# Attention over the heads of a token: block diagonal K and V in quadrants of 32 tokens, in place of 128 x 128 score tiles with a mask

## What was changed

- K and Q are no longer turned by TensorE. VectorE transposes each in blocks of 32 x 32 (`k_turn`, and a transpose in `q_first`), so that a row holds one head dimension of one of 32 tokens' places, by quadrants of 32 partitions.
- K and V (high and low halves) are written by DMA into the diagonal blocks of two cleared tensors, `KX` and `VX`: four writes of 64 KB for each of K and V of a tile, in pieces of 64 B. Before, K went in pieces of 128 B and Q in pieces of 2 KB; V was not moved.
- Scores: 32 matmuls of 64 columns for a tile (16 of 128 columns before). The weighing: 32 of 64 columns, with V stationary. Scores and outputs share one PSUM tensor of two banks. TensorE does each in one piece for a tile, not in quarters.
- VectorE's mask (four of 128 x 512 for a tile) becomes two of 128 x 256, after two ScalarE copies of that size; the split of the weights into halves is one instruction of 128 x 512 on ScalarE and one on GpSimd for a tile, not four on each.
- GpSimd adds the squares of h (two additions for a pair of row blocks), where VectorE added first and GpSimd second.
- The residual comes by DMA from HBM, not by four ScalarE copies a group. One of the output's two VectorE transposes becomes an addition.

```diff
             def spread_k(s, i):
...
+                sp.wait_ge(klo_ready, 4 * s + i + 1)
+                wait_if_any(sp, sc_done, 4 * s + i)
+                for q in range(QUADS):
+                    rows = slice(32 * q, 32 * q + 32)
+                    sp.dma_start(KX[rows, :, 32 * q:32 * q + 32], K16[rows, i % 2]).then_inc(kx_in, 16)
...
+            def scores(s, i):
+
+                pe.wait_ge(kx_in, 64 * (4 * s + i + 1))
+                pe.wait_ge(qlo_ready, 4 * s + i + 1)
+                wait_if_any(pe, o2_ready, 4 * s + i)
+                for n in range(OCT):
+                    for r in range(2):
+                        last = pe.matmul(so_oct[:, n], KX[:, r * OCT + n],
+                                         Q16[:, OCT * (i % 2) + n].rearrange("p r c -> p (r c)"),
+                                         start=(r == 0), stop=(r == 1))
                 last.then_inc(sc_done, 1)
...
+            def weigh(s, i):
+                pe.wait_ge(vx_in, 64 * (4 * s + i + 1))
+                pe.wait_ge(alo_ready, 4 * s + i + 1)
+                for n in range(OCT):
+                    for r in range(2):
+                        last = pe.matmul(so_oct[:, n], VX[:, r * OCT + n],
+                                         a16[:, n].rearrange("p r c -> p (r c)"),
+                                         start=(r == 0), stop=(r == 1))
                 last.then_inc(av_done, 1)
...
+            def k_turn(s, i):
+
+                dve.wait_ge(kn_ready, 4 * s + i + 1)
+                wait_if_any(dve, klo_ready, 4 * s + i)
+                dve.transpose(kt.rearrange("p (n g u) -> p g n u", n=OCT, g=HEADS),
+                              kr.rearrange("p g (n u) -> p g n u", u=2)).then_inc(kt_ready, 1)
...
-            def mask(s, i, j):
-
-                n = 4 * i + j
-                dve.wait_ge(sc_done, 16 * s + n + 1)
-                wait_if_any(dve, alo_ready, 16 * s + max(n - 1, 0))
-                dve.tensor_tensor(af[:, j % 2].rearrange("p (m n) -> p m n", m=4), sc[:],
-                                  blocks[:].unsqueeze(1).broadcast_to([P, 4, P]),
-                                  ALU.mult).then_inc(af_ready, 1)
...
+            def attention(s, i):
+
+                dve.wait_ge(s1_ready, 2 * (4 * s + i + 1))
+                wait_if_any(dve, alo_ready, 4 * s + i)
+                for u in range(2):
+                    last = dve.scalar_tensor_tensor(out=af[:, :, u], in0=so_part[:, :, 0, u], scalar=own[:, u:u + 1],
+                                                    in1=s1[:, :, u], op0=ALU.mult, op1=ALU.add)
+                last.then_inc(af_ready, 1)
...
-            def h_squares(s, p):
-
-                dve.wait_ge(hsq_ready, 8 * s + p + 1)
-                wait_if_any(dve, hacc_ready, 7 * s + (0 if p < 2 else max(p - 2, 1)))
-                dve.tensor_tensor(hpart[:, p % 2], hsq[:, 0], hsq[:, 1], ALU.add).then_inc(hpart_ready, 1)
...
             def group(s, more):
                 for n in range(4):
...
                     k_first(s, n)
...
+                    if n:
+                        h_low(s, 2 * n - 1)
+                    if n >= 2:
+                        out_turn(s, n - 2)
                     k_sum(s, n)
...
                     q_first(s, n)
...
+                    if n >= 2:
+                        add_x(s, n - 2)
+                    k_turn(s, n)
                     v_first(s, n)
...
+                    if n:
+                        attention(s, n - 1)
+                    h_low(s, 2 * n)
```

More of the change, by code:

```diff
@@ L97, in layer_kernel @@
         minus_ident = sb("minus_ident", [P, P], F16)
-        k_order = sb("k_order", [P, P], F16)
-        q_order = sb("q_order", [P, P], F16)
         ident32 = sb("ident32", [P, P], F32)
-        blocks = sb("blocks", [P, P], F32)
         parity = sb("parity", [P, 2], F32)
+        own = sb("own", [P, 2], F32)
         half = sb("half", [P, 2 * TILES], F32)
@@ L134, in layer_kernel @@
         work = carve(region, {
[L135 to L153, removed]
+            "KX": ((2 * OCT, P), F16), "VX": ((2 * OCT, P), F16), "xres": ((TILES, C), F32),
+            "hT": ((2, FC, GT), F16), "hf": ((2, 2 * GT), F32), "hsq": ((2, 2, GT), F32), "hacc": ((GT,), F32),
+            "K16": ((2, 2 * OCT, D), F16), "V16": ((2, 2 * OCT, D), F16), "Q16": ((2 * OCT, 2, D), F16),
+            "s1": ((OCT, 2, HEADS), F32), "af": ((OCT, 2, HEADS), F32), "a16": ((OCT, 2, D), F16),
+            "kr": ((HEADS, D), F32), "qr": ((C,), F32), "vr": ((C,), F32), "v1": ((C,), F32),
+            "kt": ((C,), F32), "qt": ((C,), F32), "o1": ((C,), F32), "o2": ((C,), F32), "o3": ((C,), F32)})
+        KX, VX, xres, hT, hf, hsq, hacc = (work[n] for n in ("KX", "VX", "xres", "hT", "hf", "hsq", "hacc"))
+        K16, V16, Q16, s1, af, a16 = (work[n] for n in ("K16", "V16", "Q16", "s1", "af", "a16"))
+        kr, qr, vr, v1, kt, qt, o1, o2, o3 = (work[n] for n in ("kr", "qr", "vr", "v1", "kt", "qt", "o1", "o2", "o3"))
+        expanded = region[:, 0:2 * 2 * OCT * P // 2]
         proj = [psum(f"proj{n}", [P, C], F32) for n in range(2)]
@@ L158, in layer_kernel @@
         tp = [psum(f"tp{n}", [P, 2 * GT], F16) for n in range(2)]
[L159 to L164, removed]
+        so = psum("so", [P, 2 * OCT, 2, HEADS], F32)
+        so_oct = so[:].rearrange("p (n r) u h -> p n (r u h)", r=2)
+        so_part = so[:].rearrange("p (n r) u h -> p n r u h", r=2)
+        so_flat = so[:].rearrange("p a u h -> p (a u h)")
+        w_banks = [tp[0][:].bitcast(F32), tp[1][:].bitcast(F32), so_flat[:, 0:C], so_flat[:, C:2 * C]]
         w_max, b_max, up_sums, dn_sums = parts[:, 0:CC], parts[:, CC:CC + 1], parts[:, 5:9], parts[:, 9:13]
@@ L211, in layer_kernel @@
[L211 to L215, removed]
+        own_ready, expanded_clear = sem("own_ready"), sem("expanded_clear")
+        kx_in, vx_in = sem("kx_in"), sem("vx_in")
@@ L223, in layer_kernel @@
         LN_STEPS = 11
+        H_ADDS = 2 * PAIRS - 1
         def wait_if_any(engine, semaphore, value):
@@ L247, in spread_k, with spread_v @@
             def spread_k(s, i):
[L249 to L265, removed]
+                sp.wait_ge(klo_ready, 4 * s + i + 1)
[3 more added lines that the diff above has]
+                    sp.dma_start(KX[rows, :, 32 * q:32 * q + 32], K16[rows, i % 2]).then_inc(kx_in, 16)
+            def spread_v(s, i):
+                sp.wait_ge(vlo_ready, 4 * s + i + 1)
+                wait_if_any(sp, av_done, 4 * s + i)
+                for q in range(QUADS):
+                    rows = slice(32 * q, 32 * q + 32)
+                    sp.dma_start(VX[rows, :, 32 * q:32 * q + 32], V16[rows, i % 2]).then_inc(vx_in, 16)
             def group(s, more):
-                spread_k(s, 0)
-                spread_q(s, 0)
+                wait_if_any(sp, stored, 64 * s)
+                sp.dma_start(xres, x_groups[s]).then_inc(res_in, 16)
                 if more:
-                    sp.wait_ge(res_ready, 4 * s + 4)
                     sp.wait_ge(xf_ready, 4 * s + 4)
                     sp.dma_start(x_next[:], x_groups[s + 1]).then_inc(x_loaded, 16)
-                for i in range(1, TILES):
+                for i in range(TILES):
                     spread_k(s, i)
-                    spread_q(s, i)
+                    spread_v(s, i)
                 for i in range(TILES):
@@ L279, in group @@
                     sp.dma_start(out_tiles[s, i], xres[:, i]).then_inc(stored, 16)
+            sp.wait_ge(wq_lo_ready, CC)
+            sp.wait_ge(expanded_clear, 1)
             group(0, True)
@@ L350, in up @@
                 last.then_inc(up_done, 1)
[L352 to L374, removed]
-                last.then_inc(sc_done, 1)
@@ L377, in weigh @@
[L377 to L386, removed]
+            def scores(s, i):
[7 more added lines that the diff above has]
+                                         start=(r == 0), stop=(r == 1))
+                last.then_inc(sc_done, 1)
@@ L417, in group @@
                 for n in range(4):
[L418 to L425, removed]
                     if begun and n == 1:
@@ L458, in group @@
                         down(s, i, g)
-                        for piece, tile, j in fill[i].get(g, ()):
-                            piece(s, tile, j)
+                        if (i, g) in fill:
+                            piece, tile = fill[i, g]
+                            piece(s, tile)
                         if i == 0 and g == 5:
@@ L487, in own_token @@
             def own_token():
-                dve.wait_ge(consts_made, 10)
+                dve.wait_ge(consts_made, 4)
                 dve.tensor_reduce(parity[:], ident32[:].rearrange("p (a u) -> p u a", u=2), AX.X,
-                                  ALU.add).then_inc(blocks_ready, 1)
-                dve.wait_ge(blocks_ready, 1)
-                b3 = blocks[:].rearrange("p (a u) -> p a u", u=2)
-                dve.tensor_tensor(b3, b3, parity[:].unsqueeze(1).broadcast_to([P, P // 2, 2]),
```

(119 more changed lines are left out.)

229 lines of the change are left out of this document (68 added, 161 removed).

## The computation

```python
xn = _layernorm(x, axis=-1)
qkv = xn @ W_qkv + b_qkv                 # 512 -> 3 * 512, as 3, 16 heads, 32
q = q * SCALE
k = jax.nn.softmax(k, axis=-1)
attn = jnp.einsum('bnhd,bngd->bnhg', q, k)
out = jnp.einsum('bnhg,bngd->bnhd', attn, v)
h = jax.nn.gelu(_ternary_linear(xn, w_up), approximate=False)   # 512 -> 2048, RMS-normed input
ffn = _ternary_linear(h, w_down)                                # 2048 -> 512, RMS-normed h
x = x + out + ffn
```

## Where the time went without the edit

| What | Value |
|---|---|
| Time, median of 3 runs | 1806.9 us (1806.63 to 1807.2) |
| Profiled execution: its time, its span | 1806.13 us, 1804.4 us |
| PE busy | 1641.7 us, 91% |
| DVE busy | 1409.4 us, 78% |
| ACT busy | 1083.0 us, 60% |
| POOL busy | 996.1 us, 55% |
| DMA packets; share of the 16 engines | 310014, of these 274016 under 512 B; 27.1% |
| Large matmuls (three lines, 6400 of 512 columns) | 530.6, 499.1, 478.8 us busy |
| PE idle at the start | 20.9 us |

### Its profile

One profiled execution on the slowest core, in us unless ns is written; L12 is line 12 of the kernel. 1 busy time (PEld: TensorE's weight loads), 2 busy tenths in 40 slices (PEclk: granted clock), 3 DMA queues, 4 the chain that ended last, 5 costly groups with the idle time before them and its releaser, 6 DMA issues.

```text
span 1804.4 us, 32772 instructions
## 1 busy us (share of the span) xinstructions
PE 1641.7 (91%) x11328; PEld 848.7 (47%) x11328; DVE 1409.4 (78%) x2018; ACT 1083.0 (60%) x1520; POOL 996.1 (55%) x872
## 2 busy tenths in 40 slices
PE   1989989899898999989899898998989999898998
PEld 0644444444444444444444444444444444444444
DVE  6787786878878687796878868677796878868686
ACT  4774756647566574655746566574656646566473
POOL 2266473655737456473654737456473654737455
PEclk9999999999999999999999999999999999999999
DMA  7031322303223131321313223041321313223032
GB/s 297 13 82 48 71 59 58 61 32 81 52 64 58 32 84 47 70 52 42 73 42 78 50 67 61 23 90 44 76 52 35 76 47 70 58 58 68 25 59 59
DMA packets 310014, 113.43 MB, mean 63 GB/s; under 512 B 274016, under 2 KB 274016, under 8 KB 309472
## 3 DMA queue, kind: packets, MB, share of 16 engines
q1 hardware_dynamic: 309984, 113.04, 27.1%
HBM read 29.10 MB, written 16.78 MB: 25 GB/s over the span
## 4 chain that ended last, share of the span: by engine, by line
issue 28%; POOL 27%; PE 19%; DVE 19%; ACT 7%; POOLq 0%; DMA 0%; DVEq 0%; ACTq 0%
POOL region L1102 10%; PE ud L402 8%; PE proj L331 5%; DVE region L675 5%; POOL region L1113 4%; POOL region L1097 4%; DVE region L684 4%; PE ud L348 3%; ACT region L887 3%; DVE region L622 3%; POOL region L1087 2%; POOL region L1091 2%; POOL region L1078 2%; POOL xs L1073 1%; DVE region L654 1%
## 5 line engine op out<-in xcount | busy, mean ns | idle before, releaser
L331 PE MATMUL proj<-wq,xT 128*128 128x512 f16 x2304 | 530.6, 380 | 20.9 <-issue 20.9
L402 PE MATMUL ud<-wdT,region 128*128 128x512 f16 x2048 | 499.1, 379 | 0.0
L348 PE MATMUL ud<-xT,wuT 128*128 128x512 f16 x2048 | 478.8, 379 | 2.0 <-ACT region L887 2.0
L1102 POOL TENSOR_TENSOR region<-region 128x512 f16<-128x512 f32 x256 | 327.7, 1285 | 85.3 <-ACT region L924 84.5
L331 PEld LDWEIGHTS proj<-wq,xT 128*128 128x128 f16 x2304 | 223.3, 98 | 282.4 <-issue 23.7
L348 PEld LDWEIGHTS ud<-xT,wuT 128*128 128x128 f16 x2048 | 193.3, 98 | 206.3 <-ACT region L887 3.8
L924 ACT CAST region<-region 128x512 f16<-128x512 f32 x256 | 159.1, 621 | 216.5 <-DVE region L664 216.5
L1113 POOL TENSOR_TENSOR region<-region 128x512 f32<-128x512 f32 x112 | 142.5, 1272 | 234.2 <-DVE region L684 234.2
L675 DVE TENSOR_SCALAR region<-region 128x1024 f16<-128x1024 f32 x128 | 134.2, 1049 | 167.7 <-ACT region L887 167.7
L402 PEld LDWEIGHTS ud<-wdT,region 128*128 128x128 f16 x2048 | 183.6, 98 | 163.3
L677 DVE SCALAR_TENSOR_TENSOR region<-region 128x1024 f16<-128x1024 f32 x128 | 210.5, 1644 | 4.4
(11 more groups left out here) (132 smaller groups left out, 2155.5 us busy)
## 6 DMA issues: line engine op xcount, KB each, us to landing
region<-region SPq DMA_DIRECT2D x384, 128.0 KB, 3.4
x_next<-in_L_attn_x_dram SPq DMA_DIRECT2D x16, 1024.0 KB, 5.3
region<-region SPq DMA_DIRECT2D x256, 64.0 KB, 2.0
out_dram<-region SPq DMA_DIRECT2D x64, 256.0 KB, 2.0
region<-in_L_ffn_w_up_dram SPq DMA_DIRECT2D x4, 1024.0 KB, 15.7
region<-in_L_ffn_w_down_dram SPq DMA_DIRECT2D x4, 1024.0 KB, 14.9
region<-in_L_attn_W_qkv_dram SPq DMA_DIRECT2D x4, 768.0 KB, 8.8
bias<-in_L_attn_b_qkv_dram SPq DMA_DIRECT2D x1, 768.0 KB, 12.2
```

The costliest lines, as they stand in the source:

```text
L331: last = pe.matmul(proj[n % 2][:], xT[:, part, c, i * P:(i + 1) * P], wq16[:, wpart, c, col * C:(col + 1) * C], start=(k == 0), stop=(k == ...
L348: last = pe.matmul(ud[f % 2][:], wuT[:, c, f * P:(f + 1) * P], xT[:, part, c, :], start=(c == 0 and part == 0), stop=(c == CC - 1 and part ...
L402: last = pe.matmul(ud[i % 2][:], hT[:, part, f, i * P:(i + 1) * P], wdT[:, f, :], start=(f == 0 and part == 0), stop=(f == FC - 1 and part ...
L1102: pool.tensor_tensor(a_lo[:, 4 * j:4 * j + 4].rearrange("p a b -> p (a b)"), af[:, j % 2], a_hi[:, 4 * j:4 * j + 4].rearrange("p a b -> p ...
```

## Forecast, written ahead of the run

The prediction took TensorE, busy 91% of the span, to bound the kernel. It summed 1806.9 - 60 (TensorE's work) - 117 (waits) + 35 (what comes back) = 1665 us, and predicted 1668 us, 8 times in 10 between 1630 and 1725 us.

## Timing with the edit

The kernel now needs 2.7% less time.

| | Before | After |
|---|---|---|
| Time, median | 1806.77 us (1806.55 to 1807.2, 4 runs) | 1757.67 us (1755.77 to 1759.34, 4 runs) |
| Ratio to before | 1 | 0.9728, 95% interval 0.9711 to 0.9745 |
| Span of the profiled execution | 1804.4 us | 1756.6 us |
| PE busy; idle (span less busy) | 1641.7; 162.7 us | 1596.2; 160.4 us |
| Mean granted clock of TensorE | 1.000 | 0.983 |

What follows compares the result with a forecast made beforehand.

Steps and rivals of the forecast that it cites:

- TensorE's work: Attention matmuls on TensorE: 282 us busy become 203 us at most; 60 us counted as saved, part being overlap.
- The old wait: Scores' wait for VectorE's mask to free their PSUM bank, 109.4 us, should go, with 7.7 us before the weighing.
- What comes back: 35 us added for VectorE pacing a group's third and fourth steps and for the last tile's chain in the down projection.
- The last tile: In the down projection, its scores, split and weighing follow each other within about 6 us; part of the 35 us.
- The pace in steps three and four: In a group's third and fourth step VectorE, about 17 us of work against TensorE's 16.6, paces; part of the 35 us.
- ScalarE and GpSimd have less to do: Across the kernel, GpSimd gains squares but loses three quarters of its splits; ScalarE only loses; no time counted.
- The forecast's strongest way to a slower kernel: K and V spreading, about 524,000 pieces: above twice 25 ns each, TensorE waits at every tile, about 1850 us.

## Review

### Why the prediction was wrong: the side was right, the size was not

The prediction was 1668 us with a range of 1630 to 1725; 1757.7 us were measured. The kernel got faster because TensorE has less work in the attention and the scores no longer wait for VectorE's mask; it got faster by only 49 us because a new wait, for GpSimd's half of the weights ahead of the weighing, cost 104.9 us, and the granted clock fell behind the longest wait of a group, which cost about 27 us more. The parts of the sum:

1. **TensorE's work: right in kind, about 15 us too small.** The forecast took 60 us off. PE's busy time fell by 45.5 us, with 27 to 30 us more from the lower clock in it, so the work fell by about 75 us (with the last weighing of a group moved and the clock at 0.999, the busy time was 73 us under that of the kernel before). The attention's matmuls went from 282 to 149 us busy, where the forecast took 203 us as a bound from the old shape's cost: the 32 matmuls of a weighing now run as one piece of 1.09 us, and before as four of about 0.4 us.
2. **The old wait: right.** The scores waited 109.4 us for VectorE to free their bank and now wait 0.0 us.
3. **What comes back: this is the step that failed.** 35 us were counted for two things, VectorE's pace in the last two steps of a group and the chain of the last tile's scores, split and weighing. That TensorE would wait for GpSimd's half of the weights at nearly every tile (62 of 64) was not in it. Measured: 104.9 us before the weighings and 10.5 us before the turned sums, 115 us in all, and the 30 us of clock (27 in busy time) that the sum did not have. 60 + 117 - 35 was forecast; 75 + 119 - 115 - 30 = 49 is what came.
4. **The last tile was mis-sized most, and this is shown.** The forecast had its scores, split and weighing follow each other within about 6 us, which is the 6.2 us of down projection that stand between them in TensorE's program. From the begin of the fourth tile's scores to its weighing it was 9.9 us in the trace, as ScalarE waited 11.09 us at the next group's x, which its program has ahead of these scores. In the last group, which has no next x, GpSimd had its half of the weights 4.8 us after the begin of the scores, and TensorE did not wait. So the 6 us held where nothing stood ahead in ScalarE's program; no run changed ScalarE's order. With the one weighing moved four pieces of the down projection later and nothing else, the kernel took 1689.3 us, 68 us less: 42 us of waiting and 27 us of busy time went, the latter with the granted clock back from 0.983 to 0.999.
5. **The pace in steps three and four was mis-sized too.** It was reasoned from sums of work, VectorE's 17 us against TensorE's 16.6, an excess of 13 us over 32 such steps. In the trace the third step took 18.55 us, with TensorE busy 16.7 and VectorE 17.4 of them, so each sum was nearly right, and the step was longer than both. With the last weighing of a group moved, 74 us of waits are left, 4.6 us a group, and VectorE is busy 11.1 to 12.0 us of every 12.5 in these steps. Moving all weighings later gave 1688.6 us with the same 74 us at other places. Some of VectorE's instructions are longer than the lines of the kernel before (Q's transpose 1047 ns against 711, the output's addition 1040 where a transpose took 702, h's low half 1789 against 1644). That VectorE alone sets these 74 us is argued, not shown: with h's high half written by ScalarE in its place, the kernel took 1730.7 us and TensorE's idle time fell by 12 us only, but the low half then took 2131 ns. What sets them is open.
6. **ScalarE and GpSimd have less to do: true of the sums, and no measure of the waits.** The forecast said that ScalarE only loses and that GpSimd loses three quarters of its splits. ScalarE gained copies of 53 us and was still busy 247 us less. GpSimd was busy 919 us, 77 less than before, and it was what TensorE waited for. Its order is part of it: the weights' low half stood behind two additions and V's low half. With V's behind it and nothing else changed, the kernel took 1731.9 us, 26 us less. But that does not add to the moved weighing: with both edits it took 1706.0 us, 17 us more than with the weighing moved alone, with the same idle time and a granted clock of 0.989. With 236 us of additions taken off GpSimd but a wait for VectorE put ahead of the split, it took 1822.9 us; less work on GpSimd without such a wait was not run.
7. **The forecast's strongest way to a slower kernel, K and V written by DMA in pieces of 64 B: did not come about.** 562,144 packets took 28.1% of the 16 engines, 14 ns each on average (0.281 x 16 x 1756.6 us / 562,144), where the forecast feared over 50 ns a piece, and no wait of TensorE for a DMA is in the trace. The Trainium skill, "DMA: Bandwidth & Descriptors", section "Why small descriptors are slow (HBM only)", says that copies within SBUF do not pay the penalty of small pieces; the trace agrees, with its 14 ns.

### What to carry to other kernels

When a change takes one engine's wait away, walk one tile through its whole chain and ask at each engine what stands ahead of it in that engine's program, and for whom that waits; sums of busy time do not tell. Put the consumer on the bounding engine later where one long idle stretch is left before it: the stretch costs its length, and the lower clock behind it cost two thirds as much again here (27 us beside 42 us). Moving the shorter waits of the other three weighings the same way gave nothing. And when a wait is moved away, add up all waits: three variants here, with the weighings or GpSimd's split at different places, ended at 73 to 74 us of waits in all.

### What the runs showed of the hardware

- **The clock falls behind short waits, but not by their length alone.** In the changed kernel an idle stretch of 2.8 us, in an engine that is busy 91% of the span, was followed by 3 to 4 us at 1.2 GHz in 15 of the 16 groups; 32 matmuls took up to 1.87 us in place of 1.09. The kernel before, past its start, has one wait of 2.8 us in its first group and none over 1.5 us else, and a mean granted clock of 1.000 over its span. With a wait of 2.2 us before the turned sums (GpSimd's order changed and the last weighing later) the clock fell in 11 of the 16 groups. With GpSimd's order alone changed, it fell behind such a wait in 7 groups and behind only one of the eight waits of 2.8 us. With the first addition of the squares back on VectorE it fell behind a wait of 2.3 us in all groups, and in most of them not behind the waits of 3.4 and 3.2 us around it. What decides between them is open. The Trainium skill, "TensorE: Matmul & The Clock Gate", section "What's actually happening", says that a clock gate passes half the pulses by default and that activity lifts it; the two levels in the trace agree.
- **VectorE and GpSimd slow each other.** GpSimd's subtraction of 128 x 512 took 1.16 us for Q and K in the changed kernel, and up to 2.13 us for V and the weights, when VectorE computed h's low half, which took up to 2.18 us beside it and 1.22 at its shortest. It is not always both: where V's subtraction began 0.12 us after h's low half, the subtraction took 2.12 us and h's low half 1.22. With 236 us of additions taken off GpSimd, VectorE's low half of h fell from 1789 to 1349 ns on average and its high half from 1183 to 793. Taking VectorE's high half away did not help V's low half (1999 and 2003 ns); the low half has two inputs from SBUF. The Trainium skill, "GPSIMD Engine Reference", section "8. Key points", names contention with VectorE's instructions that have two SBUF inputs; the trace agrees, and these are its numbers here.
- **64 columns.** A weighing or a scoring of 32 matmuls with 64 columns took 1.09 to 1.10 us at full clock with weights changed every time, and one matmul 193 ns: by an estimate from these, (1095 - 193) / 31 = 29 ns from one to the next.
